# One tile and two tiles of a group summed on TensorE in turn, basis chunks two ahead, first fetches moved

### Which function is being tuned?

```python
def _L1_gnn_ref(x, rows, cols, vals, weight):
    gathered = x[cols] * vals[:, None]
    z = jax.ops.segment_sum(gathered, rows, num_segments=x.shape[0])
    return z @ weight
...
    n = edge_vec / jnp.linalg.norm(edge_vec, axis=1, keepdims=True)
...
    def _basis(edge_attr):
        v = edge_attr * (KS - 1)
        lo = jnp.floor(v)
        f = v - lo
```

### What was edited?

In the scatter stage PE now takes the last tile of every group (all seven banks) and the tile before it of every second group only. The second tile's banks are spread over two groups, four banks and three banks, two and three groups later. GpSimd sends seven and six tiles in turn, 26 per trip instead of 24, still over four tables in turn that start anew at each trip. In the basis stage three buffers replace one or two, the squares move from DVE to ACT, and the positions and lengths of later chunks are made ahead. The edge vectors and x are fetched in the stage of the indices, and the first layer's weights are laid out by GpSimd's queue during the basis stage; a memset of DVE moves there too.

```diff
@@ stage_tiles
+            for rows_ in SPREAD:
+                sp.dma_start(x[rows_, :, :], by_node(x_in)[rows_]).then_inc(stored, 16)
+            sp.wait_ge(stored, 80)
+            sp.wait_ge(fetched, 16 * K)
...
+            for k in range(K):
+                act.dma_start(vectors[:, k, :, :].rearrange("p e w -> p (e w)"),
+                              attr3.rearrange("(k t e) w -> k t (e w)", k=K, t=P)[k]).then_inc(fetched, 16)
...
@@ stage_basis
+            pool.dma_start(w2s[:, :, :].rearrange("h i u -> h (i u)"), W2).then_inc(w_loaded, 16)
+            pool.memset(zero[:, :], 0.0).then_inc(w_zeroed, 1)
+            pool.wait_ge(w_zeroed, 1)
+            pool.dma_start(wy_d.rearrange("f b h o -> f (b h o)"), zero[:, :]).then_inc(w_laid, 16)
+            pool.dma_start(w2_d[:, 0:7].rearrange("h i u w -> h (i u w)"), W2).then_inc(w_laid, 16)
+            pool.memset(agg[0:C, :], 0.0).then_inc(cleared, 1)
...
+            pool.wait_ge(w_laid, 48 + 16 * blocks)
...
+            def square(k):
+                act.wait_ge(kept, k + 1)
+                if k >= 2:
+                    act.wait_ge(normed, k - 1)
+                act.activation(sq[k % 2][:, :, :], raw[k % 3][:, :, :], ACT.Square).then_inc(squared, 1)
+
+            def root(k):
                 act.wait_ge(normed, k + 1)
-                act.activation(norm[:, :], norm[:, :], ACT.Sqrt).then_inc(rooted, 1)
-                act.wait_ge(clipped, k + 1)
+                act.activation(norm[k % 2][:, :], norm[k % 2][:, :], ACT.Sqrt).then_inc(rooted, 1)
+
+            def hats(k):
+                act.wait_ge(capped, k + 1)
                 if k >= 2:
                     act.wait_ge(made, k - 1)
                 for n in range(4):
-
-                    if n or k:
-                        act.wait_ge(hatted, 4 * k + n)
-                    act.activation(hab[:, :, :], clip[k % 2][:, :, :], ACT.Abs, bias=knot[:, n:n + 1])\
-                       .then_inc(away, 1)
+                    if 4 * k + n >= 2:
+                        act.wait_ge(hatted, 4 * k + n - 1)
+                    act.activation(hab[n % 2][:, :, :], clip[k % 3][:, :, :], ACT.Abs, bias=knot[:, n:n + 1]).then_inc(away, 1)
                     act.wait_ge(away, 4 * k + n + 1)
-                    act.activation(hat[k % 2][:, :, :, n].rearrange("p t w -> p w t"), hab[:, :, :], ACT.Relu,
+                    act.activation(hat[k % 2][:, :, :, n].rearrange("p t w -> p w t"), hab[n % 2][:, :, :], ACT.Relu,
                                    bias=knot[:, 4:5], scale=-1.0).then_inc(hatted, 1)
+
+            act.wait_ge(consts, 5)
+            square(0)
+            square(1)
+            root(0)
+            for k in range(K):
+                hats(k)
+                if k + 2 < K:
+                    square(k + 2)
+                if k + 1 < K:
+                    root(k + 1)
...
 
...
+            def clipped_positions(k):
+                dve.wait_ge(turned_ready, k + 1)
+                if k >= 3:
+                    dve.wait_ge(united, k - 2)
+                    dve.wait_ge(squared, k - 2)
+                    dve.wait_ge(hatted, 4 * k - 8)
+                dve.tensor_copy(raw[k % 3][:, :, :], turned[k % 2][:, :, :]).then_inc(kept, 1)
+                dve.wait_ge(kept, k + 1)
+                dve.tensor_scalar(clip[k % 3][:, :, :], raw[k % 3][:, :, :], 3.0, 0.0, ALU.mult, ALU.max).then_inc(clipped, 1)
+                dve.wait_ge(clipped, k + 1)
+                dve.tensor_scalar(clip[k % 3][:, :, :], clip[k % 3][:, :, :], 3.0, None, ALU.min).then_inc(capped, 1)
+
+            def lengths(k):
+
+                dve.wait_ge(squared, k + 1)
+                if k >= 2:
+                    dve.wait_ge(united, k - 1)
+                dve.tensor_reduce(norm[k % 2][:, :], sq[k % 2][:, :, :].rearrange("p w t -> p t w"), AX_X, ALU.add)\
+                   .then_inc(normed, 1)
+
+            def unit(k):
+                dve.wait_ge(rooted, k + 1)
+                dve.reciprocal(norm[k % 2][:, :], norm[k % 2][:, :]).then_inc(inverted, 1)
+                dve.wait_ge(inverted, k + 1)
+                dve.tensor_tensor(uni_all[:, J + P * k:J + P * k + P, :].rearrange("p t w -> p w t"), raw[k % 3][:, :, :],
+                                  bc(norm[k % 2][:, :], [P, 3, P], 1), ALU.mult).then_inc(united, 1)
+
+            clipped_positions(0)
+            clipped_positions(1)
+            lengths(0)
...
             for k in range(K):
-                dve.wait_ge(turned_ready, k + 1)
-                if k >= 2:
-                    dve.wait_ge(hatted, 4 * k - 4)
-                dve.tensor_copy(raw[:, :, :], turned[k % 2][:, :, :]).then_inc(scaled, 1)
-                dve.wait_ge(scaled, 3 * k + 1)
-                dve.tensor_tensor(sq[:, :, :], raw[:, :, :], raw[:, :, :], ALU.mult).then_inc(squared, 1)
-                dve.wait_ge(squared, k + 1)
-                dve.tensor_reduce(norm[:, :], sq[:, :, :].rearrange("p w t -> p t w"), AX_X, ALU.add).then_inc(normed, 1)
-                dve.tensor_scalar(clip[k % 2][:, :, :], raw[:, :, :], 3.0, 0.0, ALU.mult, ALU.max).then_inc(scaled, 1)
-                dve.wait_ge(rooted, k + 1)
-                dve.reciprocal(norm[:, :], norm[:, :]).then_inc(inverted, 1)
-                dve.wait_ge(inverted, k + 1)
-                dve.tensor_tensor(uni_all[:, J + P * k:J + P * k + P, :].rearrange("p t w -> p w t"), raw[:, :, :],
-                                  bc(norm[:, :], [P, 3, P], 1), ALU.mult).then_inc(scaled, 1)
-                dve.wait_ge(scaled, 3 * k + 3)
-                dve.tensor_scalar(clip[k % 2][:, :, :], clip[k % 2][:, :, :], 3.0, None, ALU.min).then_inc(clipped, 1)
-                if k >= 1:
-                    products(k - 1)
-            products(K - 1)
+                if k + 2 < K:
+                    clipped_positions(k + 2)
+                if k + 1 < K:
+                    lengths(k + 1)
+                unit(k)
+                products(k)
+            dve.wait_ge(united, K)
...
@@ stage_tensor_product
-            sp.dma_start(w2s[:, :, :].rearrange("h i u -> h (i u)"), W2).then_inc(w_loaded, 16)
+            for q in range(4):
+                sp.dma_start(wy[C * q:C * q + C, :, :].rearrange("f b k -> f (b k)"),
+                             wy_d.rearrange("f b h o -> f (b h o)")).then_inc(wy_loaded, 16)
             sp.wait_ge(w_zeroed, 2)
             for j in range(J):
                 sp.dma_start(w1b[10 * j:10 * j + 10, 2 * (j % 4) + j // 4, :], W1).then_inc(w1_loaded, 16)
-            sp.dma_start(wy_d.rearrange("f b h o -> f (b h o)"), zero[0:C, 0:BLOCKS_ * P]).then_inc(w_laid, 16)
-            sp.dma_start(w2_d[:, 0:7].rearrange("h i u w -> h (i u w)"), W2).then_inc(w_laid, 16)
             far = table[NODES:NODES + EXTRA, :].rearrange("(p r) c -> p (r c)", p=P)
             for first in range(0, 100 * C, 800):
                 sp.dma_start(far[:, first:first + 800], zero[:, 0:800]).then_inc(far_zeroed, 16)
-            sp.wait_ge(w_scaled, 3)
-            sp.dma_start(w2_d[:, 7:10].rearrange("h i u w -> h (i u w)"),
-                         wsc[:, :, :].rearrange("h i u -> h (i u)")).then_inc(w_laid, 16)
-            sp.wait_ge(w_laid, 48)
...
-            sp.wait_ge(w_laid, 48 + 16 * blocks)
-            for q in range(4):
-                sp.dma_start(wy[C * q:C * q + C, :, :].rearrange("f b k -> f (b k)"),
-                             wy_d.rearrange("f b h o -> f (b h o)")).then_inc(wy_loaded, 16)
             sp.wait_ge(far_zeroed, 16 * 4)
...
-            chain.do(dve.memset(agg[0:C, :], 0.0))
...
@@ stage_scatter
     m_ = Maker(nc, ctx)
-    BANKED = 2
-    SENT = J - BANKED
+    MOST = J - 1
+    LAST, SECOND = J - 1, J - 2
+    SENT = [MOST - b % 2 for b in range(U)]
+    FIRST = [sum(SENT[:b]) for b in range(U)]
+    TRIP_TURNS = [len(range(k, sum(SENT), TABLES)) for k in range(TABLES)]
     ROUND = 1.5 * 2 ** 23
-    SENTS = SENT * C
     ALL = NB * C
     BANKS = -(-ALL // 512)
-    line = [m_.sb(f"sc_line{b}", [P, SENT, P]) for b in range(U)]
+    PARTS_ = (range(0, BANKS // 2 + 1), range(BANKS // 2 + 1, BANKS))
...
@@ GpSimd
-                        for j in range(SENT):
-                            turn, k = divmod(b * SENT + j, TABLES)
-                            pool.wait_ge(scattered[k], trip * (16 * SENT * U // TABLES) + 16 * turn + 16)
+                        for j in range(SENT[b]):
+                            turn, k = divmod(FIRST[b] + j, TABLES)
+                            pool.wait_ge(scattered[k], trip * (16 * TRIP_TURNS[k]) + 16 * turn + 16)
                             pool.sem_inc(flushed if j == TABLES - 1 else started, 1)
...
@@ ScalarE
-                        m = act.snap((p * TRIPS + it) * U + b + 1)
+                        trip = act.snap(p * TRIPS + it)
+                        m = act.snap(trip * U + b + 1)
                         act.wait_ge(totalled, m + 1)
                         act.wait_ge(flushed, m)
```

(197 more changed lines are left out.)

81 lines of the change are left out of this document (34 added, 47 removed).

### Where does the old version spend its time?

The page is one execution under the profiler, slowest core; times in us unless marked ns, Lnnn a source line. Parts: engine busy times, 40 slices in busy tenths (PEclk is TensorE's granted clock), DMA queues, the critical chain, the costliest instruction groups (busy, mean ns, idle before and its releaser), DMA issues. The chain is left out here.

```text
span 13695.9 us, 312547 instructions
## 1 busy us (share of the span) xinstructions
PE 10672.5 (78%) x79641; PEld 6218.9 (45%) x79641; DVE 7445.4 (54%) x21679; ACT 9914.0 (72%) x37173; POOL 9523.5 (70%) x9002
## 2 busy tenths in 40 slices
PE   1888888799999999799976666667666667666666
PEld 1444444445555555588863333334333334333333
DVE  4888888866666666555543333334333334333333
ACT  3444444466666666577759888886888886988887
POOL 1666666567777777577747777775777775777775
PEclk5999999999999999799979999998999998999998
DMA  3333333233333333100001111111111111111110
GB/s 115 69 69 68 68 69 69 60 46 44 44 44 44 44 44 41 32 12 12 12 16 21 21 21 21 21 20 23 21 21 21 21 21 21 21 21 21 21 21 21
DMA packets 989769, 487.13 MB, mean 36 GB/s; under 512 B 662198, under 2 KB 928902, under 8 KB 987908
## 3 DMA queue, kind: packets, MB, share of 16 engines
q0 software_dynamic: 426368, 147.29, 9.5%
q1 hardware_dynamic: 502370, 209.22, 6.3%
q10 hardware_dynamic: 60960, 129.78, 3.4%
HBM read 412.95 MB, written 72.58 MB: 35 GB/s over the span
## 5 line engine op out<-in xcount | busy, mean ns | idle before, releaser
L724 POOL DMA_INDIRECT got_s<-table,idx_s x4992 | 4767.7, 955 | 1603.2 <-issue 1483.9
L768 ACT ACTIVATE xk_s<-got_s,bas_s 128x32 f32<-128x32 f32 x19968 | 4421.0, 309 | 370.6 <-DMA got_s<-table,idx_s 357.5
L880 PE MATMUL cross_s<-spot_s,xk_s 128*128 128x256 f32 x9984 | 3450.4, 438 | 1532.4 <-ACT xk_s L768 1320.0
L880 PEld LDWEIGHTS cross_s<-spot_s,xk_s 128*128 128x128 f32 x9984 | 1623.8, 201 | 3284.8 <-issue 1761.5
L783 DVE TENSOR_TENSOR agg<-agg,out_s 128x16 f32 x5040 | 819.9, 163 | 3773.6 <-PE out_s L838 3767.6
L1581 POOL DMA_INDIRECT sums_d<-sc_acc,sc_row x1248 | 2075.0, 1663 | 701.4 <-issue 359.3
L1725 PE MATMUL sc_bank<-sc_wide,sc_owner 128*128 128x512 f32 (+1 forms) x5880 | 2296.1, 548 | 46.2 <-DVEq L1657 42.6
L1027 POOL DMA_INDIRECT p_got<-table,p_idx x1672 | 1600.3, 957 | 804.0 <-issue 478.6
L817 DVE TENSOR_TENSOR spot_s<-bas_s,place_s 128x256 f32<-128x256 f32 x4992 | 2079.1, 417 | 2.6
L1605 ACT ACTIVATE sc_wide<-sc_hot,sc_msg 128x100 f32<-128x100 f32 x6656 | 1827.2, 456 | 0.0
L1725 PEld LDWEIGHTS sc_bank<-sc_wide,sc_owner 128*128 128x128 f32 x5880 | 1086.2, 190 | 1265.9 <-issue 1251.3
(11 more groups left out here) (297 smaller groups left out, 10483.0 us busy)
## 6 DMA issues: line engine op xcount, KB each, us to landing
p_hid<-hid_d ACTq DMA_DIRECT2D x209, 512.0 KB
sc_line<-srcf_d SPq DMA_DIRECT2D x209, 384.0 KB
got_s<-table,idx_s POOLq DMA_INDIRECT x4992
bas_s<-basis_d SPq DMA_DIRECT2D x624, 80.0 KB
p_win<-table SPq DMA_DIRECT2D x1680, 2.0 KB
p_got<-table,p_idx POOLq DMA_INDIRECT x1672
sc_win<-table SPq DMA_DIRECT2D x1664, 2.0 KB
sums_d<-sc_acc,sc_row POOLq DMA_INDIRECT x1248
```

The costliest lines, as they stand in the source:

```text
L724: pool.indirect_dma_start(out=got[b][:, j, :], out_offset=None, in_=table[:, :], in_offset=bass.IndirectOffsetOnAxis(ap=idx[b][:, j:j + 1] ...
L768: ins = act.activation(xk[s][:, j, k, :], got[b][:, j, :], ACT.Copy, scale=bas[b][:, j, k:k + 1])
L880: ins = pe.matmul(cross[j // 2][:, :, j % 2, :], xk[s][:, j, :, :].rearrange("p k c -> p (k c)"), spot[s][:, j, :, :].rearrange("p k n -> ...
```

### How long did it take before?

| what | before |
|---|---|
| median of 3 runs (lowest, highest) | 13698.49 us (13697.69, 13705.43) |
| the profiled execution, its span | 13698.05 us, 13695.9 us |
| mean granted TensorE clock | 0.937 |
| busy share of the span: PE, DVE, ACT, POOL | 78%, 54%, 72%, 70% |
| scatter stage, 4000 to 4100 us: PE, DVE, ACT, POOL busy | 96.13, 65.87, 70.77, 75.67 us |
| same stretch: granted clock, DMA share | 1.00, 0.33 |
| PE's matmuls into the banks | first 2751.5 us, last 5525.9 us |
| SP's wait for the load of x | 8.5 us |

### What did the forecast say?

The prediction took GpSimd's DMAs to bound the scatter stage after the change and ACT the basis chunks. Gains of 125 us (scatter stage) and 105 us (head) led to 13,468 us, range 13,390 to 13,570.

### Did it help?

Faster: a run takes 1.7% less time than it did.

The change takes the kernel from 13701.96 us (median of 4 runs) to 13462.34 us (median of 4 runs, 13461.70 to 13463.03): ratio 0.9825, 95% interval 0.9808 to 0.9842.

What follows compares the result with a forecast made beforehand.

Steps and rivals of the forecast that it cites:

- The bottleneck passes from PE to GpSimd, with a floor of 12.5 us per group: Scatter stage: without its wait for ACT, GpSimd needs 1.92 us per DMA, 6.5 DMAs per group, so it sets the pace.
- 0.1 us per group for accumulating DMAs that have not landed: Scatter stage: each trip's first two DMAs follow predecessors on the same table by two places; estimated cost 0.1 us per group.
- in the worst case a stall of 5 us per trip on a table: Scatter stage: accumulating DMAs take some 7 us to land, about 14.3 us per group, kernel 13,820 us; chance of slower 0.04.
- PE could do a group in about 10.4 us: Scatter stage: a quarter of PE's bank matmuls, 2.85 us per group, goes away from a group of 13.2 us.
- The scatter stage gives 125 us: Scatter stage: a group falls from 13.2 to 12.6 us over 208 groups, a gain of 125 us.
- The basis gives 70 us, x and the first vectors 12 us: Head: ACT paces 13 basis chunks, 5.5 us gained on each, about 70 us; x and first vectors give about 12 us.
- Laying out the weights behind the basis gives 20 to 25 us: First layer's setup: the weights' chain through DRAM goes behind the basis; about 20 to 25 us gained, other setup remains.
- The head gives 105 us: Before the first layer's loop: basis, weights' layout, x and first vectors together give 105 us.

### Why was the prediction right, and where it was not?

The main cause of the measured gain is that the change took PE, which paced the scatter stage at 13.2 us per group, out of the way, and that GpSimd's indirect DMAs then paced it at 12.48 us: 6.5 DMAs of 1.92 us. Of the 235 us between the two traces the scatter stage gave 143 and the head 97, most of it by basis chunks of 6.2 us instead of 13.3. The new limit was shown from both sides. With six DMAs per group instead of 6.5, a tile of every second group being left out of the sums, the kernel took 13261.6 us, 201 us less, in proportion to their number; with a third of PE's bank matmuls left out it took 13454.1 us, 8 us less. The whole change took 13462.3 us, the scatter stage alone 13548.0 us.

- **The bottleneck passes from PE to GpSimd, with a floor of 12.5 us per group.** The bottleneck is right, and the pace was 12.48 us. That the floor fits so well is luck: two errors in it cancel. The forecast took off all 49.7 us that the trace puts down to ACT (30 gaps of 1.66 us), but a gap of 0.30 us stands before every DMA in any case. With it left in, a DMA of the kernel before, which takes 1.66 us itself, costs 1.96 us and a group 12.8 us; over 208 groups that is a gain of 83 us in place of 125. Nor did the DMAs keep their length: in the changed kernel they took 1.63 us in the mean, and with the gap 1.92 us came out.
- **0.1 us per group for accumulating DMAs that have not landed, and in the worst case a stall of 5 us per trip on a table.** Neither showed. The trace puts 65 gaps of the whole stage down to such DMAs; 64 of them are the usual 0.30 us, one is 1.86 us.
- **PE could do a group in about 10.4 us.** Right: with only four DMAs per group, the other tiles being left out of the sums, PE was free of GpSimd, and a group took 10.63 us at a granted clock of 1.00.
- **The scatter stage gives 125 us.** It gave 143 us in the traces, and the kernel with its part of the change alone was 149.5 us faster. The pace alone is worth 147 us, as it was better by 0.1 us per group than forecast. The prediction left out what follows: GpSimd is now behind at the end of the stage. PE's last bank matmul starts 258 us earlier than before, but the next stage begins 18.6 us after it where it was 3.8 us, because the last DMAs still have to be sent and landed. From ACT's last copy to the next stage 33.0 us pass instead of 26.2, so this end costs 7 us; the stage's start gave 3.
- **The basis gives 70 us, x and the first vectors 12 us.** ACT did set the pace of the chunks, but their time was mis-sized: 7.5 us were forecast, 6.2 us measured. The forecast summed mean durations of ACT, but successive activations overlap: a pair of 0.58 and 0.97 us repeats every 1.37 us. Nor does its 5.5 us of gain per chunk follow from 13.3 and 7.5, which leave 5.8. From the first basis work to the first layer norm the two together gained 86 us (189.9 to 103.8): 80 between the first store and the last, 10 behind the last store, where x was loaded before, less 3.5 ahead of the first store, where a memset held DVE up (told below). What failed is that the moved fetches were taken as free. The fetch of the edge vectors runs beside the load of the source indices, which DVE could read at 15.59 instead of 9.00 us, and the index stage ended 7.6 us later. In the kernel with the scatter stage's change alone, which has no such fetch, DVE read them at 9.02 us; no kernel moved that fetch by itself. In the timelines (start, duration, and what the engine waited for), the first row of the kernel before, the others of the changed one:

```profile
9.00 1.03 DVE L148 CAST ti_srcf<-ti_srci 128x1664 f32<-128x1664 int32 x1 [1.91 <-DMA ti_srci<-in_src_dram]
...
0.81 6.82 ACTq L188 DMA_DIRECT2D vectors<-in_edge_attr_dram  x13
...
15.59 1.03 DVE L152 CAST ti_srcf<-ti_srci 128x1664 f32<-128x1664 int32 x1 [7.38 <-DMA ti_srci<-in_src_dram]
```

- **Laying out the weights behind the basis gives 20 to 25 us.** 18 us: 40.8 to 22.5 us of setup.
- **The head gives 105 us.** 97 us, with the 7.6 us of the fetches taken off. By the difference of the whole change to the scatter stage alone it is 85.7 us, as with the new head the scatter stage took 10 us longer and the stages behind it 8.
- **Nothing was forecast behind the scatter stage**, and 9 us were given back there, in stages whose code the change does not touch. From the stage behind it to the end 8166.2 us passed before, 8167.4 us with the scatter stage's change alone, 8175.1 us with the whole change, and 8175.2 to 8183.1 us in three kernels that have the whole change and leave out some work of the scatter stage. So the loss goes with the head's change; why stays open.

That the total came out 6 us off is luck as well, because these misses cancel: 18 us more from the scatter stage, 8 less from the head, 9 given back, and 4 us gained in the first layer that nobody counted.

The timeline of the changed kernel shows the loss by the memset in the basis stage (start, duration, engine):

```profile
44.30 10.76 POOL L270 MEMSET agg<- 32x12640 f32 x1
44.53 10.75 DVE L364 TENSOR_SCALAR ba_clip<-ba_clip 128x384 f32<-128x384 f32 x1
...
55.20 0.57 DVE L371 TENSOR_REDUCE ba_norm<-ba_sq 128x128 f32<-128x384 f32 x1
```

A memset that took DVE 10.6 us in the first layer's setup was given to GpSimd to run behind the basis. It did not run behind it: a clip of DVE, 0.36 us elsewhere, began 0.23 us after it and ended 0.22 us after its end, and DVE did nothing else for that time; ACT waited 9.9 us for DVE's next operation. This is why the clips of the whole stage have a mean of 1159 ns. What this hold costs was not run by itself.

### What carries over to other kernels?

When work leaves a bottleneck engine for another one, price a unit on the receiving engine without its present waits, but with the gap that stands before every unit (here 1.66 and 0.30 us for a DMA), and multiply by the new count: that floor, not the freed engine's time, is the new pace. The price of a unit can change too, here to 1.63 us. Then look at the stage's end, since an engine that has become the limit with a queue ahead of it ends later than the others. Nor is a fetch or a memset free because it was moved beside other work: here a load beside the fetch came 6.6 us later, and the memset held an operation of another engine for 10.4 us. The rows of the engines beside it show this.

### What did the runs show of the hardware?

In these traces GpSimd and DVE hold each other up. An indirect DMA takes GpSimd 1.55 us, but longer where it begins inside one of two DVE operations with both inputs in SBUF, the comparison (L1678) and the product behind it (L1682). In the timelines of DVE and of GpSimd in the changed kernel:

```profile
4086.79 1.09 DVE L1678 TENSOR_TENSOR sc_same<-sc_line,sc_srcf 128x896 f32<-128x896 f32 x1 [0.65 <-PE sc_shared L1798]
...
4110.27 1.09 DVE L1678 TENSOR_TENSOR sc_same<-sc_line,sc_srcf 128x896 f32<-128x896 f32 x1 [0.45 <-PE sc_shared L1798]
```

```profile
4075.54 1.74 POOL L1623 DMA_INDIRECT sums_d<-sc_acc,sc_row  x1 [0.30 <-issue]
4086.91 2.40 POOL L1623 DMA_INDIRECT sums_d<-sc_acc,sc_row  x1 [0.30 <-issue]
4098.90 1.97 POOL L1623 DMA_INDIRECT sums_d<-sc_acc,sc_row  x1 [0.30 <-ACT sc_acc L1643]
4110.46 2.33 POOL L1623 DMA_INDIRECT sums_d<-sc_acc,sc_row  x1 [0.30 <-issue]
```

The DMA at 4086.91 begins with 0.97 us of DVE's comparison left and takes 0.85 us longer; the one at 4110.46 has 0.90 us left and takes 0.78 us longer. Between 3000 and 5200 us 177 of 1152 DMAs begin inside these two operations and take 0.43 us longer in the mean; 302 begin inside the product of 3.48 us, which has one input in PSUM, and keep their 1.55 us. The mean of 1619 ns against 1552 is 91 us over 1352 DMAs, now on the path, where before GpSimd had time to spare. Before the change the first DMA of nearly every group began there, 165 of 1011 in the same stretch, 0.67 us longer in the mean; this is why the DMAs became shorter. The Trainium skill, "GPSIMD Engine Reference", section "Key points", says that GpSimd shares its SBUF interfaces with VectorE and contends with DVE instructions that have two SBUF inputs or run in a 2-port mode. The trace agrees for the DMAs here, 0.43 us longer beside two inputs in SBUF and none beside one. The clip that the memset held for 10.4 us has one tensor as its input, and no row shows its mode. That this sharing is the mechanism was not tested by a run of its own.

PE's clock fell where PE had to wait. The table by stretches of 1 us of the changed kernel (busy us of PE, PEld, DVE, ACT, POOL, then granted clock, DMA share, GB/s):

```profile
4106.00:4107.00 1.00, 0.78 (x4) 0.35 (x2) 1.00 (x1) 1.00 (x6) 0.69 (x2) 1.00 0.53 97
4107.00:4108.00 1.00, 0.00 (x0) 0.00 (x0) 1.00 (x1) 0.39 (x2) 1.00 (x1) 1.00 0.49 17
4108.00:4109.00 1.00, 0.62 (x6) 0.62 (x6) 0.96 (x4) 0.00 (x0) 0.69 (x2) 1.00 0.16 2
...
4111.00:4112.00 1.00, 1.00 (x3) 0.77 (x3) 1.00 (x3) 0.00 (x0) 1.00 (x1) 0.50 0.14 7
4112.00:4113.00 1.00, 1.00 (x2) 0.34 (x1) 0.96 (x2) 0.00 (x0) 0.79 (x1) 0.50 0.01 1
...
4115.00:4116.00 1.00, 1.00 (x4) 0.42 (x3) 0.00 (x0) 0.00 (x0) 1.00 (x1) 1.00 0.51 21
```

PE stands still for 1.6 us at 4107 while DVE is late and for 0.6 us at 4110, and from 4111 on it works at 0.50, 1.2 GHz, for some 3 us before it is back at 2.4 GHz; the mean of 4000 to 4400 us is 0.91, and the mean of the bank matmuls of 512 columns rose from 592 to 635 ns. The clock went with PE's wait for DVE's products in these 400 us: 0.95 with 10.5 us of it (six DMAs per group), 0.91 with 25.8 us, 0.78 with 56.3 us (a third of the bank work left out), and 1.00 with none (before the change, and with four DMAs per group). The Trainium skill, "TensorE: Matmul & The Clock Gate", section "A second HAM failure mode: psum-queue depth-cycling", describes a clock that swings between its two levels when PE idles briefly between groups of matmuls; the trace agrees. It cost nothing here, as PE is not the limit: at 0.78 the kernel was 8 us faster, not slower. The clock is a consequence of the new bottleneck and no cause of the time.
